# Cross-attention with mean and deviation: row maxima turned on VectorE, a one-column Exp behind the root, and score-first phases

## The chip, the cores and the metric

The kernel runs on one core of a Trainium2 chip. The time is device microseconds (us) from start to end of one execution; the median of three runs of the kernel before is 2730.78 us (2730.56 to 2732.72). A core has five engines that run side by side and meet at semaphores: TensorE (PE: matmuls, PEld: its weight loads), VectorE (DVE), ScalarE (ACT), GpSimd (POOL) and SyncE (SP, which issues the DMAs here).

## The reference

```
q = Wq x + bq;  k = Wk kv + bk;  v = Wv kv + bv        # 8 batches, 512 channels, 1024 positions, 16 heads of 32
attn = softmax(where(mask, (q/sqrt(32)) . k, -inf))     # per head: 1024 queries x 1024 keys
mean = attn @ v;   ex2 = attn @ (v*v)
std  = sqrt(relu(ex2 - mean*mean))
out  = (instance_norm(x) * std + mean) * mask           # float32 throughout
```

There are 8 x 16 = 128 heads, taken in 32 groups of four (128 channels a group). The softmax needs the largest score of each query ahead of the exponentials.

## The kernel before, in words

`project` computes q, k and v batch by batch and puts them into DRAM, q and k each as a high and a low part in the float32r format. `attend` then walks the 32 groups; groups 0 to 2 and the last are written out, the rest is a loop. Within a group, `j` counts the four heads.

A head has eight key tiles `kt` of 128 keys. For each key tile TensorE makes two score tiles (`scores`, L828: 128 keys by 512 queries, two halves of the queries), ScalarE turns each into `probs` by an Exp (L911), and TensorE multiplies `probs` with v and v squared into `pv` (`products`, L840). Beside this, TensorE makes the scores of the head two further on a second time, with queries as rows (`max_job`, L138: two matmuls of 512 columns), only to find each query's maximum; VectorE reduces each job to one column (`take_max`, L154). There are eight jobs in a head, one for 128 queries. The score matmul reads the negated maxima as two extra rows of q (high and low part), so `scores` of a head need them in place.

To bring the maxima from a column per job to rows, TensorE transposes an array of 128 x 8 by a matmul with an identity (`turn`, L145), VectorE splits the result into high and low rows (`take_rows`, L164 and L166), and two DMAs put them into q (`load_maxrow`, L125). For head j+1 that happens within head j.

The order is written out by hand. A head has three phases, with key tiles (0, 1, 2), (3, 4, 5) and (6, 7). In a phase TensorE alternates one max job and two score tiles, and then does the `products` of the phase before: 8 matmuls behind phase 0 (the two tiles left of the head before), 12 behind each other phase. Phase 1 begins with the `turn`. Score tiles go round three PSUM banks, so a score tile waits for the Exp of the tile that had its bank last. The last of the 64 tiles of a group is the exception: `bank_of` gives it bank 1 in place of bank 0, so it waits for the tile two before it, not three. Max jobs go round two pairs of banks; a job waits until the job two before it is reduced. One of these pairs also takes the softmax sums of the group before (`sums`, L854), which follow phase 2 of head 0; ScalarE copies them out (`take_sums`, L924) ahead of the Exps of head 1.

ScalarE has other work in head 0: for the group two back it squares the mean, normalises x, takes the relu (L941) and the root (`root`, L945). Exp and Sqrt need different activation tables; the table load is an instruction that stands ahead of the first user. VectorE adds the first three key tiles' `probs` (`add_first`, L995, two halves, behind the max jobs of phases 1 and 2); in head 2 it also inverts the sums of the group before. GpSimd adds the other five tiles and finishes the group two back.

Of the kernel before, what the change touches and what calls it, by code (L numbers as in the profile page):

```python
# [31 lines left out]
P = 128  # L32
# [19 lines left out]
class Maxima:  # L52
# [6 lines left out]
    JOBS = 8  # L59
    SUM_PAIR, TURN_PAIR = 0, 1  # L60

    def __init__(self, nc, ctx, T, scratch):
        GH = self.GH
        self.KT = T // P
        self.scratch = scratch

# [12 lines left out]
        self.negmax = sb("negmax", [P, 2, self.KT], F32)  # L79
        self.negmax_rows = sb("negmax_rows", [self.KT, 2, P], F32R)  # L80
        self.ones = sb("ones", [P, self.HD], F32)
        self.ident = sb("ident", [P, P], F32)
# [4 lines left out]
        self.ident_in = sem("ident_in")  # L87
# [4 lines left out]
        self.turned = sem("turned")  # L92
        self.rows_hi = sem("rows_hi")
# [4 lines left out]
    def constants(self, pool):  # L98

        pool.memset(self.k_sb[self.MASK_ROW:self.ROWS, :, :].bitcast(F32), 1.0).then_inc(self.ones_done, 1)  # L100
        pool.wait_ge(self.ones_done, 1)
        pool.memset(self.q_sb[self.MASK_ROW:self.ROWS, :, :].bitcast(F32), 1.0).then_inc(self.ones_done, 1)
        pool.wait_ge(self.ones_done, 2)
        pool.memset(self.ones[:, :], 1.0).then_inc(self.ones_done, 1)

# [14 lines left out]
    def load_maxrow(self, sp, g, j):  # L120
# [21 lines left out]
    def turn(self, pe, g, j, jobs):  # L142

        pe.wait_ge(self.max_taken, jobs)
        pe.transpose(self.qk_max[0:self.KT, self.TURN_PAIR, 0, 0:P], self.negmax[:, j % 2, :],  # L145
                     self.ident[:, :]).then_inc(self.turned, 1)

    def take_max(self, dve, g, j, n):
# [3 lines left out]
        if n == 0:  # L152
            wait(dve, self.turned, head - 1)
        dve.tensor_reduce(self.negmax[:, j % 2, n:n + 1], self.qk_max[:, (n + 1) % 2, :, :], AX_XY, ALU.max,  # L154
                          negate=True).then_inc(self.max_taken, 1)
# [32 lines left out]
def project(nc, x, kv, mask, wqT, bq, wkT, bk, wvT, bv, ident_in, scratch, norm_ab, mx):  # L188
# [13 lines left out]
    MAX0, TURN0, ROWS0, MAX1 = 2, 11, 11, 12  # L202
# [3 lines left out]
    with ExitStack() as ctx:  # L206
# [68 lines left out]
        def _(sp):  # L275
# [57 lines left out]
            sp.dma_start(mx.ident[:, :], ident_in).then_inc(mx.ident_in, 16)  # L333
# [106 lines left out]
        def _(dve):  # L440
# [84 lines left out]
            def first_heads(t):  # L525

                if MAX0 <= t < MAX0 + mx.KT:
                    mx.take_max(dve, 0, 0, t - MAX0)
                if t == ROWS0:
                    mx.take_rows(dve, 0, 0)  # L530
                if MAX1 <= t < MAX1 + mx.KT:
# [49 lines left out]
        def _(pe):  # L581
# [10 lines left out]
            def first_heads(t):  # L592
# [5 lines left out]
                if t == TURN0:  # L598
                    pe.wait_ge(mx.ident_in, 16)
                    mx.turn(pe, 0, 0, mx.JOBS)  # L600
                if MAX1 <= t < MAX1 + mx.KT:
                    if t == MAX1:
                        pe.wait_ge(mx.rows_done, 1)
# [32 lines left out]
def attend(nc, x, out, scratch, sum_rows, recip_rows, norm_ab, mx):  # L636
# [5 lines left out]
    TILES = ((0, 1, 2), (3, 4, 5), (6, 7))  # L642
    PHASES = len(TILES)
# [6 lines left out]
    with ExitStack() as ctx:  # L650
# [28 lines left out]
        ab = sb("ab", [P, 2], F32)  # L679
        score = psum("score", [P, 3, QH])  # L680
# [24 lines left out]
        std_done = sem("std_done")  # L705
        x_in = sem("x_in")
# [115 lines left out]
        def _(pe):  # L822
            def scores(g, j, kt, half):
                if kt == 0 and half == 0:
                    pe.wait_ge(maxrow_in[j], 32 * (g + 1))
# [32 lines left out]
            def body(g):  # L858
                for j in range(GH):
                    head = 4 * g + j  # L860
                    for p in range(PHASES):
                        if p == 1 and has_head(g, j + 1):
                            mx.turn(pe, g, j + 1,
                                    JOBS * (head + 2) + len(TILES[0]) if has_head(g, j + 2) else JOBS * HEADS)
                        for kt in TILES[p]:
                            if kt == 4:
                                scores(g, j, kt, 0)
                            if has_head(g, j + 2):
                                if kt == 1 and j == 1 and exists(g - 1):
                                    pe.wait_ge(sums_taken, 2 * g)  # L870
                                if kt == 4:
                                    pe.wait_ge(mx.rows_done, head + 2)
                                mx.max_job(pe, g, j + 2, kt)
                            if kt != 4:
                                scores(g, j, kt, 0)
                            scores(g, j, kt, 1)
# [14 lines left out]
        def _(act):  # L891
# [94 lines left out]
        def _(dve):  # L986
# [210 lines left out]
```

## Time and profile before

| | |
|---|---|
| median of three runs | 2730.78 us |
| the profiled execution | 2729.55 us, span 2727.7 us, granted TensorE clock 0.993 |
| busy share of the span | PE 96%, PEld 53%, DVE 75%, ACT 61%, POOL 68% |
| projection | to about 564 us |
| attention | from about 564 us to 2696 us, then the last group's tail |

Busy time of TensorE is that of pipelined matmuls whose ends are modelled: a matmul that starts late because its weights were loaded late still counts as busy, so the share doesn't show such losses. The chain of waits shows them: there each piece ends where the next begins, and the same pair of matmuls stands once with a short and once with a long time.

### The profile page before, as it was taken

To read this page: it belongs to the slowest core of one execution; us is meant where nothing else is said; L and a number is where in the kernel's file an instruction comes from. 1 tells how busy PE (TensorE), PEld (TensorE's weight loads), DVE (VectorE), ACT (ScalarE), POOL (GpSimd) and SP (SyncE) were. 2 spreads that over 40 slices of the span, in tenths; PEclk is the share of its full clock that TensorE was granted. 3 is DMA by queue.
4 is the path that set the end of the run, shared out by engine and by line. 5 is a ranking of instruction groups with operands and counts; after the bars stand their busy time and mean duration, and the time that the engine had idled before them with its cause. 6 is when DMAs were issued, how large, how long until landed. Compare 5 with 4: busy or idle time off the path is not lost.

```text
span 2727.7 us, 43785 instructions
## 1 busy us (share of the span) xinstructions
PE 2631.3 (96%) x11136; PEld 1432.5 (53%) x11136; DVE 2051.3 (75%) x2056; ACT 1664.7 (61%) x2948; POOL 1865.0 (68%) x790
## 2 busy tenths in 40 slices
PE   7999999989999999999999999999999999999995
PEld 5888888754444444444444444444444444444441
DVE  6555555568888888888888888888888788888885
ACT  4333333245666666666666666666666666666664
POOL 1000000047888888888888888888888888888882
PEclk9999999989999999999999999999999999999998
DMA  7666666522333333333333333333333333333332
GB/s 256 221 230 228 226 227 231 179 78 75 92 95 94 94 94 97 100 98 102 94 100 96 94 94 94 94 99 100 97 97 96 97 96 96 97 95 94 94 95 71
DMA packets 215444, 327.80 MB, mean 120 GB/s; under 512 B 83248, under 2 KB 135600, under 8 KB 215408
## 3 DMA queue, kind: packets, MB, share of 16 engines
q1 hardware_dynamic: 215408, 327.36, 40.6%
q8 instruction: 18, 0.29, 0.0%
q14 instruction: 18, 0.15, 0.0%
HBM read 190.65 MB, written 101.97 MB: 107 GB/s over the span
## 4 chain that ended last, share of the span: by engine, by line
PE 73%; issue 3%; ACT 2%; DMA 1%; DVE 0%; POOL 0%; ACTq 0%; SPq 0%; POOLq 0%; DVEq 0%
PE pv L840 34%; PE qk_max L138 19%; PE score L828 17%; PE qk_max L854 2%; ACT probs L911 1%; PE qk_max L145 1%; ACT L911 0%; DMA recip<-recip_rows 0%; DMA recip_rows<-recip_m 0%; ACTq L910 0%; POOL sq L1113 0%; POOLq L650 0%; SPq L779 0%; POOL mean_ L1112 0%; DMA v_sb_<-v_rows 0%
## 5 line engine op out<-in xcount | busy, mean ns | idle before, releaser
L911 ACT ACTIVATE probs<-score 128x512 f32<-128x512 f32 x2048 | 1069.0, 601 | 533.8 <-PE score L828 523.4
L154 DVE TENSOR_REDUCE negmax<-qk_max 128x1 f32<-128x1024 f32 x1024 | 1195.2, 1213 | 257.9 <-PE qk_max L138 257.9
L840 PE MATMUL pv<-probs,vv_sb 128*64 128x512 f32 x4096 | 963.4, 602 | 0.0
L1095 POOL TENSOR_TENSOR last<-last,probs 128x1024 f32<-128x1024 f32 x378 | 900.4, 2382 | 45.1 <-ACT probs L911 19.0
L1091 POOL TENSOR_TENSOR last<-probs 128x1024 f32<-128x1024 f32 x126 | 299.1, 2374 | 747.7 <-ACT probs L911 747.7
L138 PE MATMUL qk_max<-k_sb,q_sb 97*128 97x512 f32 x2048 | 704.6, 425 | 9.9 <-PEq L206 6.8
L828 PE MATMUL score<-q_sb,k_sb 99*128 99x512 f32 x2048 | 674.0, 405 | 36.0 <-ACT probs L911 36.0
L840 PEld LDWEIGHTS pv<-probs,vv_sb 128*64 128x64 f32 x4096 | 259.7, 136 | 484.8 <-issue 413.2
L138 PEld LDWEIGHTS qk_max<-k_sb,q_sb 97*128 97x128 f32 x2048 | 340.9, 189 | 304.8 <-issue 214.5
L828 PEld LDWEIGHTS score<-q_sb,k_sb 99*128 99x128 f32 x2048 | 386.1, 189 | 213.7 <-ACT probs L911 136.9
L995 DVE TENSOR_REDUCE first<-probs 128x512 f32<-128x1536 f32 x256 | 486.7, 1902 | 0.3 <-ACT probs L911 0.3
L1105 POOL TENSOR_TENSOR added<-last,first 128x1024 f32<-128x1024 f32 x126 | 298.8, 2372 | 22.0 <-POOL last L1095 20.9
L404 ACT ACTIVATE out_hi<-proj,bqk 128x512 fp32r<-128x512 f32 x128 | 88.2, 689 | 271.8 <-PE proj L586 245.0
L586 PE MATMUL proj<-in_hi,w_hi 128*128 128x512 f32 x512 | 201.1, 393 | 18.8 <-DVE in_lo L461 17.2
L487 DVE SCALAR_TENSOR_TENSOR out_lo<-proj,bqk,out_hi 128x512 fp32r<-128x512 f32 x128 | 95.7, 749 | 149.8 <-ACT out_hi L404 149.8
L586 PE MATMUL proj<-in_lo,w_hi 128*128 128x512 f32 x512 | 200.4, 391 | 0.0
L586 PE MATMUL proj<-in_hi,w_lo 128*128 128x512 f32 x512 | 200.3, 391 | 0.0
L918 ACT ACTIVATE pv_sb<-pv 128x512 f32<-128x512 f32 x128 | 76.7, 599 | 107.2 <-PE pv L840 107.0
L164 DVE CAST negmax_rows<-qk_max 8x128 fp32r<-8x128 f32 x128 | 35.6, 278 | 127.1 <-PE qk_max L145 127.1
L586 PEld LDWEIGHTS proj<-in_hi,w_hi 128*128 128x128 f32 x512 | 96.8, 189 | 39.9 <-issue 19.1
L495 DVE TENSOR_TENSOR v_sb<-proj,bv_sb 128x512 f32<-128x512 f32 x64 | 44.3, 692 | 87.1 <-PE proj L586 74.8
L586 PEld LDWEIGHTS proj<-in_hi,w_lo 128*128 128x128 f32 x512 | 96.8, 189 | 20.5
(70 smaller groups left out, 1755.3 us busy)
## 6 DMA issues: line engine op xcount, KB each, us to landing
q_sb<-q_hi SPq DMA_DIRECT2D x256, 128.0 KB
k_sb<-k_hi SPq DMA_DIRECT2D x256, 128.0 KB
raw<-x SPq DMA_DIRECT2D x32, 512.0 KB, 7.0
raw<-kv SPq DMA_DIRECT2D x32, 512.0 KB, 3.3
q_hi<-out_hi SPq DMA_DIRECT2D x32, 512.0 KB, 2.7
q_lo<-out_lo SPq DMA_DIRECT2D x32, 512.0 KB, 4.0
k_hi<-out_hi SPq DMA_DIRECT2D x32, 512.0 KB, 2.7
k_lo<-out_lo SPq DMA_DIRECT2D x32, 512.0 KB, 3.6
```

The costliest lines, as they stand in the source:

```text
L138: mm = pe.matmul(self.qk_max[:, (n + 1) % 2, half, :], self.q_sb[0:self.MAX_ROW, s, n * P:(n + 1) * P], self.k_sb[0:self.MAX_ROW, s, cols] ...
L154: dve.tensor_reduce(self.negmax[:, j % 2, n:n + 1], self.qk_max[:, (n + 1) % 2, :, :], AX_XY, ALU.max, negate=True).then_inc(self.max_take ...
L404: act.activation(out_hi[:, o % 2, half * HALF:(half + 1) * HALF], ps[t % BANKS][:, :], ACT.Identity, bias=bqk[:, n, o:o + 1]).then_inc(out ...
L487: dve.scalar_tensor_tensor(out_lo[:, o % 2, cols], ps[t % BANKS][:, :], bqk[:, n, o:o + 1], out_hi[:, o % 2, cols].bitcast(F32), ALU.add, ...
L586: mm = pe.matmul(ps[t % BANKS][:, :], lhsT, rhs, start=(n == 0), stop=(n == len(pairs) - 1))
L828: pe.matmul(score[:, bank_of(i), :], k_sb[0:ROWS, j, kt * P:(kt + 1) * P], q_sb[0:ROWS, j, halves()[half]], start=True, stop=True).then_in ...
L840: mm = pe.matmul(pv[64 * half:64 * half + 64, :], vv_sb[:, j, kt, :], probs[:, j % 2, kt, cols], start=(kt == 0), stop=(kt == KT - 1))
L911: act.activation(probs[:, j % 2, kt, cols], score[:, bank_of(i), :], ACT.Exp, scale=SCALE).then_inc(probs_ready, 1)
L995: dve.tensor_reduce(first3[:, j % 2, cols], probs[:, j % 2, 0:3, cols].rearrange("p k q -> p q k"), AX_X, ALU.add).then_inc(first_added, 1)
L1091: pool.tensor_tensor(last5[:, :], probs[:, j % 2, 3, :], probs[:, j % 2, 4, :], ALU.add).then_inc(last_added, 1)
L1095: pool.tensor_tensor(last5[:, :], last5[:, :], probs[:, j % 2, kt, :], ALU.add).then_inc(last_added, 1)
L1105: pool.tensor_tensor(added[:, j, :], last5[:, :], first3[:, j % 2, :], ALU.add).then_inc(totalled, 1)
```

## The change

There are three parts. First, the maxima are turned on VectorE: `take_max` writes plain maxima into a 128 x 32 array, `take_rows` makes the negated high part (a reduce over one element, rounded to float32r) and the negated low part (a reduce over two), and turns the array in 32 x 32 blocks. `load_maxrow` copies it in four DMAs of 16 rows of 128 bytes. TensorE's `turn`, the identity and its load are gone. `take_rows` of head j+2 now follows that head's own last `take_max`, in phase 2 of head j; in the projection, heads 0 and 1 both get theirs. Second, `root` ends with an Exp of one column. Third, a phase begins with one score tile, and max jobs stand between pairs of score tiles.

```diff
     def load_maxrow(self, sp, g, j):
         s = j % self.GH
         sp.wait_ge(self.rows_done, 4 * g + j + 1)
-        for n in range(2):
-            sp.dma_start(self.q_sb[self.MAX_ROW + n:self.MAX_ROW + n + 1, s, :].bitcast(F32).rearrange(
-                             "a (t q) -> a t q", q=P),
-                         self.negmax_rows[:, n, :].bitcast(F32)
+        for b in range(P // self.HD):
+            to = self.q_sb[self.MAX_ROW:self.ROWS, s, :].bitcast(F32).rearrange("a (n b c) -> a n b c", b=P // self.HD,
+                                                                               c=self.HD)
+            sp.dma_start(to[:, :, b, :], self.turned[b * self.HD:b * self.HD + 2 * self.KT, :]
                          ).then_inc(self.maxrow_in[s], 16)
...
-    def turn(self, pe, g, j, jobs):
-
-        pe.wait_ge(self.max_taken, jobs)
-        pe.transpose(self.qk_max[0:self.KT, self.TURN_PAIR, 0, 0:P], self.negmax[:, j % 2, :],
-                     self.ident[:, :]).then_inc(self.turned, 1)
...
     def take_rows(self, dve, g, j):
-        head = 4 * g + j
-        turned = self.qk_max[0:self.KT, self.TURN_PAIR, 0, 0:P]
-        dve.wait_ge(self.turned, head + 1)
-        if j:
-            dve.wait_ge(self.maxrow_in[j - 1], 32 * (g + 1))
-        dve.tensor_copy(self.negmax_rows[:, 0, :], turned).then_inc(self.rows_hi, 1)
-        dve.wait_ge(self.rows_hi, head + 1)
-        dve.tensor_tensor(self.negmax_rows[:, 1, :], turned, self.negmax_rows[:, 0, :].bitcast(F32),
-                          ALU.subtract).then_inc(self.rows_done, 1)
+        head, KT = 4 * g + j, self.KT
+        dve.wait_ge(self.max_taken, self.JOBS * (head + 1))
+        dve.tensor_reduce(self.maxima[:, self.HI:self.HI + KT].bitcast(F32R),
+                          self.maxima[:, self.MAX:self.MAX + KT].rearrange("p (n o) -> p n o", o=1),
+                          AX_X, ALU.max, negate=True).then_inc(self.parts_done, 1)
+        dve.wait_ge(self.parts_done, 2 * head + 1)
+        with self.nc.allow_low_precision(reason="the low part of a float32r pair"):
+            dve.tensor_reduce(self.maxima[:, self.LO:self.LO + KT].bitcast(F32R),
+                              self.maxima[:, :].rearrange("p (t n) -> p n t", n=KT)[:, :, 0:3:2],
+                              AX_X, ALU.add, negate=True).then_inc(self.parts_done, 1)
+        dve.wait_ge(self.parts_done, 2 * head + 2)
+        if not (isinstance(head, int) and head == 0):
+            last = j - 1
+            dve.wait_ge(self.maxrow_in[last % self.GH], 64 * (g + last // self.GH + 1))
+        dve.transpose(self.turned[:, :], self.maxima[:, :]).then_inc(self.rows_done, 1)
...
+    ORDER = ("SMSSMSSMS", "SMSSMSSMS", "SMSSMS")
...
                     for p in range(PHASES):
-                        if p == 1 and has_head(g, j + 1):
-                            mx.turn(pe, g, j + 1,
-                                    JOBS * (head + 2) + len(TILES[0]) if has_head(g, j + 2) else JOBS * HEADS)
-                        for kt in TILES[p]:
...
+                        n, job = 2 * TILES[p][0], TILES[p][0]
+                        for what in ORDER[p]:
+                            if what == "S":
+                                scores(g, j, n // 2, n % 2)
+                                n += 1
+                            else:
+                                if job == 1 and j == 1 and exists(g - 1):
                                     pe.wait_ge(sums_taken, 2 * g)
+                                if has_head(g, j + 2):
+                                    mx.max_job(pe, g, j + 2, job)
+                                job += 1
...
             def root(f):
                 act.wait_ge(relu_done, f + 1)
                 act.activation(std, sq[:, :], ACT.Sqrt).then_inc(std_done, 1)
+                act.activation(table[:, :], ones[:, 0:1], ACT.Exp).then_inc(table_back, 1)
...
                     for p in range(PHASES):
-                        if p == 1 and has_head(g, j + 1):
-                            mx.take_rows(dve, g, j + 1)
                         if has_head(g, j + 2):
                             for n in TILES[p]:
                                 mx.take_max(dve, g, j + 2, n)
+                            if p == PHASES - 1:
+                                mx.take_rows(dve, g, j + 2)
                         if p:
                             add_first(g, j, p - 1)
```

TensorE, phase 2 of the fourth head of a group, in the loop, before (`qk_max` is a max job, `score` a score tile, `pv` the products):

```order
L138 MATMUL qk_max<-k_sb,q_sb 128x512 [waits max_taken]
L138 MATMUL qk_max<-k_sb,q_sb 128x512
L41 REGISTER_ALU
L828 MATMUL score<-q_sb,k_sb 128x512 [waits probs_ready]
L41 REGISTER_ALU
L828 MATMUL score<-q_sb,k_sb 128x512 [waits probs_ready]
L41 REGISTER_ALU
L138 MATMUL qk_max<-k_sb,q_sb 128x512 [waits max_taken]
L138 MATMUL qk_max<-k_sb,q_sb 128x512
L41 REGISTER_ALU
L828 MATMUL score<-q_sb,k_sb 128x512 [waits probs_ready]
L41 REGISTER_ALU
```

and the same place now:

```order
L830 MATMUL score<-q_sb,k_sb 128x512 [waits probs_ready]
L41 REGISTER_ALU
L139 MATMUL qk_max<-k_sb,q_sb 128x512 [waits max_taken]
L139 MATMUL qk_max<-k_sb,q_sb 128x512
L41 REGISTER_ALU
L830 MATMUL score<-q_sb,k_sb 128x512 [waits probs_ready]
L41 REGISTER_ALU
L830 MATMUL score<-q_sb,k_sb 128x512 [waits probs_ready]
L41 REGISTER_ALU
L139 MATMUL qk_max<-k_sb,q_sb 128x512 [waits max_taken]
L139 MATMUL qk_max<-k_sb,q_sb 128x512
L41 REGISTER_ALU
```

The first score tile has moved ahead of the first max job, and one score tile in place of two stands behind the last max job; between the second and the fourth score tile there is now as before the third tile and one max job.

VectorE at the end of a head, in the loop, before (`negmax<-qk_max` is one `take_max`, `first<-probs` one `add_first`):

```order
L154 TENSOR_REDUCE negmax<-qk_max 128x1 [waits max_ready]
L151 REGISTER_ALU
L154 TENSOR_REDUCE negmax<-qk_max 128x1 [waits max_ready]
L995 TENSOR_REDUCE first<-probs 128x512 [waits probs_ready]
L151 ISA
L154 TENSOR_REDUCE negmax<-qk_max 128x1 [waits turned,max_ready]
```

and the same place now, in the second head of a group:

```order
L149 TENSOR_REDUCE maxima<-qk_max 128x1 [waits max_ready]
L146 REGISTER_ALU
L149 TENSOR_REDUCE maxima<-qk_max 128x1 [waits max_ready]
L155 ISA
L156 TENSOR_REDUCE maxima<-maxima 128x8 [waits max_taken]
L159 ISA
L161 TENSOR_REDUCE maxima<-maxima 128x8 [waits parts_done]
L164 REGISTER_ALU
L168 STREAM_TRANSPOSE turned<-maxima 128x32 [waits maxrow_in2,parts_done]
L994 TENSOR_REDUCE first<-probs 128x512 [waits probs_ready]
L146 REGISTER_ALU
L149 TENSOR_REDUCE maxima<-qk_max 128x1 [waits rows_done,max_ready]
```

Three short instructions, each waiting for the one before it, now stand between the last `take_max` of a head and its second `add_first`; the two of before stood at the start of phase 1.

ScalarE around the root in the loop, before:

```order
L945 ACT_TABLE_LOAD
L945 ACTIVATE std<-sq 128x1024 [waits relu_done]
L924 ACTIVATE sum_sb<-qk_max 128x512 [waits sums_ready,sums_stored]
L924 ACTIVATE sum_sb<-qk_max 128x512 [waits sums_ready]
L911 ACT_TABLE_LOAD [waits score_ready,totalled]
L911 ACTIVATE probs<-score 128x512 [waits pv_done]
```

and now:

```order
L943 ACT_TABLE_LOAD
L943 ACTIVATE std<-sq 128x1024 [waits relu_done]
L944 ACT_TABLE_LOAD
L944 ACTIVATE table<-ones 128x1
L922 ACTIVATE sum_sb<-qk_max 128x512 [waits sums_ready,sums_stored]
L922 ACTIVATE sum_sb<-qk_max 128x512 [waits sums_ready]
L909 ACTIVATE probs<-score 128x512 [waits score_ready,totalled,pv_done]
```

The load of the Exp table has moved from behind the two copies of the sums, where it waited for a score, to ahead of them, where it waits for nothing but the root. In the last group's tail there are two roots with no Exp between them; before they shared one Sqrt load.

## Rows read from the trace of the kernel before

**Rows 1.** The page, part 1: busy time and share of the span by engine.

```profile
PE 2631.3 (96%) x11136; PEld 1432.5 (53%) x11136; DVE 2051.3 (75%) x2056; ACT 1664.7 (61%) x2948; POOL 1865.0 (68%) x790
```

**Rows 2.** Chain that ended last, one whole head: start us, us, what.

```profile
1066.10 0.66 PE qk_max L138 x2
...
1068.18 0.64 PE qk_max L138 x2
...
1069.29 1.87 PE pv L840 x8
1071.16 0.20 PE qk_max L145
1071.36 0.47 PE qk_max L138 x2
...
1074.39 2.73 PE pv L840 x12
1077.12 0.67 PE qk_max L138 x2
...
1079.20 2.73 PE pv L840 x12
```

**Rows 3.** The same chain, phase 2 of a group's fourth head.

```profile
1092.90 0.67 PE qk_max L138 x2
...
1094.33 0.60 ACT probs L911
...
1095.47 2.73 PE pv L840 x12
```

**Rows 4.** The same chain, from the sums through phase 0 of head 1.

```profile
1047.51 1.90 PE qk_max L854 x16
...
1053.46 1.87 PE pv L840 x8
```

**Rows 5.** The same chain, phase 1 of a group's head 0.

```profile
1103.33 0.20 PE qk_max L145
...
1106.64 1.43 PE pv L840 x5
```

**Rows 6.** ScalarE's timeline: start us, us, engine, line, operation, tiles.

```profile
1045.72 1.28 ACT L945 ACT_TABLE_LOAD   x1
1047.01 1.06 ACT L945 ACTIVATE std<-sq 128x1024 f32<-128x1024 f32 x1
1048.57 0.60 ACT L924 ACTIVATE sum_sb<-qk_max 128x512 f32<-128x512 f32 x1 [0.50 <-PE qk_max L854]
...
1050.05 1.28 ACT L911 ACT_TABLE_LOAD   x1
...
1067.03 3.15 ACT L911 ACTIVATE probs<-score 128x512 f32<-128x512 f32 x6 [2.75 <-PE score L828]
```

**Rows 7.** VectorE's timeline from phase 2 of one head to phase 0.

```profile
1077.82 2.36 DVE L154 TENSOR_REDUCE negmax<-qk_max 128x1 f32<-128x1024 f32 x2 [0.61 <-PE qk_max L138]
1080.09 1.91 DVE L995 TENSOR_REDUCE first<-probs 128x512 f32<-128x1536 f32 x1
1082.62 3.49 DVE L154 TENSOR_REDUCE negmax<-qk_max 128x1 f32<-128x1024 f32 x3 [0.62 <-PE qk_max L138]
```

**Rows 8.** Groups by shape, short VectorE instructions: busy us, mean ns, idle before.

```profile
L166 DVE TENSOR_TENSOR negmax_rows<-qk_max,negmax_rows 8x128 fp32r<-8x128 f32 x128 | 35.6, 278 | 4.4
L1025 DVE TENSOR_REDUCE recip_m<-recip_mask 128x32 f32<-128x64 f32 x32 | 7.1, 220 | 5.4 <-DVE recip_mask L1022 5.2
L475 DVE COPY sums<-sum 128x4 f32 x6 | 1.0, 159 | 0.0
```

**Rows 9.** SyncE's own waits: total us, times, longest us.

```profile
SPq L125 <- DVE negmax_rows L166: 750.1, 127, 12.1
```

**Rows 10.** The same chain, a score behind products, and the last root.

```profile
2665.38 0.44 PE score L828
...
2720.80 1.07 ACT std L945
```

More of the change, by code:

```diff
@@ L59 @@
     JOBS = 8
-    SUM_PAIR, TURN_PAIR = 0, 1
+    SUM_PAIR = 0
+    HI, LO, MAX = 0, 8, 16
     def __init__(self, nc, ctx, T, scratch):
@@ L65, in __init__ @@
         self.scratch = scratch
+        self.nc = nc
         def sb(name, shape, dt):
@@ L78, in __init__ @@
         self.k_sb = sb("k_sb", [P, GH, T], F32R)
-        self.negmax = sb("negmax", [P, 2, self.KT], F32)
-        self.negmax_rows = sb("negmax_rows", [self.KT, 2, P], F32R)
+        self.maxima = sb("maxima", [P, self.HD], F32)
+        self.turned = sb("turned", [P, self.HD], F32)
         self.ones = sb("ones", [P, self.HD], F32)
-        self.ident = sb("ident", [P, P], F32)
         self.qk_max = psum("qk_max", [P, 2, 2, self.QH])
@@ L86, in __init__ @@
         self.ones_done = sem("ones_done")
-        self.ident_in = sem("ident_in")
         self.qk_in = [sem(f"qk_in{i}") for i in range(GH)]
@@ L91, in __init__ @@
         self.max_taken = sem("max_taken")
-        self.turned = sem("turned")
-        self.rows_hi = sem("rows_hi")
+        self.maxima_clear = sem("maxima_clear")
+        self.parts_done = sem("parts_done")
         self.rows_done = sem("rows_done")
@@ L104, in constants @@
         pool.memset(self.ones[:, :], 1.0).then_inc(self.ones_done, 1)
+        pool.memset(self.maxima[:, :], 0.0).then_inc(self.maxima_clear, 1)
     def load_qk(self, sp, g, j):
@@ L152, in take_max @@
         if n == 0:
-            wait(dve, self.turned, head - 1)
-        dve.tensor_reduce(self.negmax[:, j % 2, n:n + 1], self.qk_max[:, (n + 1) % 2, :, :], AX_XY, ALU.max,
-                          negate=True).then_inc(self.max_taken, 1)
+            wait(dve, self.rows_done, head)
+        dve.tensor_reduce(self.maxima[:, self.MAX + n:self.MAX + n + 1], self.qk_max[:, (n + 1) % 2, :, :], AX_XY,
+                          ALU.max).then_inc(self.max_taken, 1)
     def take_rows(self, dve, g, j):
-        head = 4 * g + j
-        turned = self.qk_max[0:self.KT, self.TURN_PAIR, 0, 0:P]
-        dve.wait_ge(self.turned, head + 1)
-        if j:
-            dve.wait_ge(self.maxrow_in[j - 1], 32 * (g + 1))
-        dve.tensor_copy(self.negmax_rows[:, 0, :], turned).then_inc(self.rows_hi, 1)
-        dve.wait_ge(self.rows_hi, head + 1)
-        dve.tensor_tensor(self.negmax_rows[:, 1, :], turned, self.negmax_rows[:, 0, :].bitcast(F32),
-                          ALU.subtract).then_inc(self.rows_done, 1)
+        head, KT = 4 * g + j, self.KT
[13 more added lines that the diff above has]
+        dve.transpose(self.turned[:, :], self.maxima[:, :]).then_inc(self.rows_done, 1)
 TILES_PER_GROUP = 64
@@ L185, in before_in_bank, with project @@
     return at
-def project(nc, x, kv, mask, wqT, bq, wkT, bk, wvT, bv, ident_in, scratch, norm_ab, mx):
+def project(nc, x, kv, mask, wqT, bq, wkT, bk, wvT, bv, scratch, norm_ab, mx):
     B, C, T = x.shape
@@ L200, in project @@
     TPB = 2 * TILES + TT
-    MAX0, TURN0, ROWS0, MAX1 = 2, 11, 11, 12
+    MAX0, ROWS0, MAX1, ROWS1 = 2, 11, 12, 21
     assert TPB % BANKS == 0 and CT == 4 and NH == 2
@@ L525, in first_heads @@
             def first_heads(t):
+                if t == MAX0:
+                    dve.wait_ge(mx.maxima_clear, 1)
                 if MAX0 <= t < MAX0 + mx.KT:
@@ L530, in first_heads @@
                     mx.take_rows(dve, 0, 0)
+                if t == ROWS1:
+                    mx.take_rows(dve, 0, 1)
                 if MAX1 <= t < MAX1 + mx.KT:
@@ L679, in attend @@
         ab = sb("ab", [P, 2], F32)
+        table = sb("table", [P, 1], F32)
         score = psum("score", [P, 3, QH])
@@ L705, in attend @@
         std_done = sem("std_done")
+        table_back = sem("table_back")
         x_in = sem("x_in")
@@ L824, in scores @@
                 if kt == 0 and half == 0:
-                    pe.wait_ge(maxrow_in[j], 32 * (g + 1))
+                    pe.wait_ge(maxrow_in[j], 64 * (g + 1))
                 i = 2 * KT * j + 2 * kt + half
@@ L1152, in _, with cross_attention @@
             variance(LAST - 1)
-def cross_attention(nc, x, kv, mask, wqT, bq, wkT, bk, wvT, bv, ident_in, out):
+def cross_attention(nc, x, kv, mask, wqT, bq, wkT, bk, wvT, bv, out):
     B, C, T = x.shape
@@ L1168, in cross_attention @@
         mx = Maxima(nc, ctx, T, scratch)
-        project(nc, x, kv, mask, wqT, bq, wkT, bk, wvT, bv, ident_in, scratch, norm_ab, mx)
+        project(nc, x, kv, mask, wqT, bq, wkT, bk, wvT, bv, scratch, norm_ab, mx)
         attend(nc, x, out, scratch, sum_rows, recip_rows, norm_ab, mx)
@@ L1188 @@
         "bv": np.ascontiguousarray(L0_xattn_bv),
-        "identity": np.eye(P, dtype=np.float32),
     }
```

16 lines of the change are left out of this document (removed).

## The prediction

> **What bounds the kernel now.** I read the page first: TensorE is busy for 96% of the span, with VectorE at 75% and GpSimd at 68% [rows 1]. A busy TensorE may still lose time between matmuls, so the chain of waits came next, in order of time over one group of the loop. It runs on TensorE nearly without a break, so each loss there is a loss of the kernel, and each is read as a long piece against a short one. A pair of matmuls that follows its like takes 0.47 us (0.235 for one). The first pair behind the products takes 0.66 to 0.67 [rows 2, 3]: 0.20 more, since its weights come late. The third max job of phase 0 takes 0.64 [rows 2]. It waits until VectorE has reduced the first: that reduction starts 0.04 behind the job, and the job it releases can start 1.56 later, 1.60 in all, while two pairs of score tiles and a max job between them fill 1.40. So the loss is 0.2.
>
> By the starts in [rows 2], phase 0 takes 3.19 ahead of its products, phase 1 3.23, phase 2 2.08. The products take 1.87, 2.73 and 2.73. Three places are longer. Phase 2 of a group's fourth head takes 1095.47 - 1092.90 = 2.57 [rows 3]: its last score tile waits for the Exp of the second tile. Phase 0 of the second head runs from 1047.51 + 1.90 = 1049.41 to 1053.46, 4.05 [rows 4]: ScalarE's root with its two table loads stands ahead of the Exps [rows 6]. Phase 1 of head 0 takes 3.31 [rows 5].
>
> **Maxima turned on VectorE: TensorE's side.** 128 turns go. The turn shows at 0.20 [rows 2], but the pair behind it then takes 0.47, so the two together take 0.67, as a pair without a turn does: the turn stands where the late weights would. Taking it away gives back next to nothing by itself.
>
> **Score-first phases.** A single score tile behind the products took 0.44 [rows 10]; I take 0.43 (0.235 + 0.20). Phases 0 and 1 become 0.43, five pairs of 0.467, the 0.20 for the third max job (its distance from the first job is as before), and 0.235: 3.20. Phase 2 becomes 0.43 + 3 x 0.467 + 0.235 = 2.07. Per head that is +0.01 - 0.03 - 0.01 = -0.03. With 126 heads that still carry max jobs: **-4 us**. Head 0's phase 1 falls from 3.31 to 3.20, 0.08 more than counted, as ScalarE, with its first score 0.24 earlier, is through with the mean's square before the products end; 30 times: **-2 us**.
>
> **The last tile of a group.** From [rows 3]: the second Exp ends at 1094.33 + 0.60, which is 2.03 into the phase; the tile's matmul (0.235, ending at 2.57) starts 0.30 later. Now the first score ends at 0.43 and its Exp is out of the way when the second score ends, at 0.43 + 0.467 + 0.235 = 1.13. That one's Exp starts 0.04 later and ends at 1.77; the last tile starts at 2.07 and the phase ends at 2.30. TensorE would have come there at 1.83, so 0.24 of the wait stays. The gain is 0.27, in 31 groups: **-8 us**.
>
> **The Exp behind the root.** Count from the start T of phase 2 of head 0. Exps follow at 0.53 (3.15 for six, [rows 6]), the second not before its score: they start at 0.47, 1.17, 1.70 and 2.22, and the last ends at 2.82. Then come a table load (1.29 to the next start, [rows 6]), the root (1.06) and, new here, the second load (1.29), until 6.48. The one-column Exp isn't in the trace. An operation of 512 columns takes 0.60 and one of 1024 1.06 [rows 6], so the part without columns is 0.14; bounds 0 and 0.60, I take 0.15. The sums end on TensorE at 2.07 + 2.73 + 1.90 = 6.70, their first half before that, so neither copy waits long any more: they end at 7.80. The first Exp ends at 8.40 and the fourth score can start at 8.70 (TensorE would be there at 8.53); the fifth waits for the second Exp until 9.23; with a max job and the last score the phase ends at 10.16, 3.46 from the sums' end against 4.05. The gain is 0.6 in the 30 groups with a root: **-18 us**. The max job that takes the sums' bank waits for the copies, now 0.5 later than before; at 8.05 it is just not late.
>
> What the load costs is the point here. Its rows show 1.28 us with the next operation 0.01 behind it. The Trainium skill, "ScalarE: Activation LUTs", section "What ACT_TABLE_LOAD costs", says that a switch of sets takes the load of about 1283 ns and a drain of about 1380 on top, 2.66 us in all. The trace shows the load and no drain at either of the two loads of a group. By that page the sum would lose its largest term (a rival below).
>
> **VectorE's side.** The two operations of before cost 0.28 each, at the start of phase 1, where VectorE has time. The three new ones stand where it has least: between the last reduction of phase 2 and the first of phase 0. There VectorE sat idle for 0.62 ahead of 1082.62 [rows 7]; work that isn't held up starts about 0.08 before its predecessor's end (1077.82 + 2.36 = 1080.18 against 1080.09), so about 0.69 is free. The new operations have no row. The short ones there are take 0.16 (4 columns) and 0.22 (64 in, 32 out) [rows 8]; I take 0.16, 0.17 and 0.19. A wait of VectorE for itself costs 4.4 / 128 = 0.03 in the old pair and 5.2 / 28 = 0.19 at the other reduce [rows 8]. With three waits of 0.03 the three take 0.62: covered, by 0.07. Bounds: 0.45 (the shortest row, no waits), nothing; 1.35 (0.22, 0.22, 0.34 for a turn as slow as twice the short ones, three waits of 0.19), 0.66 late. I take **0**, since the old pair, in the same place of the code, had the short wait. The second and third head of a group are exposed to it (62 phases); the fourth head's last tile leaves 0.24 more (31 phases), and behind head 0 stand the sums.
>
> **DMAs.** Four issues in place of two a head. SyncE stood waiting for the rows 127 times, 750.1 us in all, 5.9 a head [rows 9], and the rows are now ready about a phase before it asks. Their landing has some ten us until the next head's first score. So this costs nothing; if that cover went, each late us would be one in 128 heads.
>
> **The tail.** The first of the last two roots puts a load and the one-column Exp ahead of the copies of the last sums: 1.29 + 0.15. The last root starts at 2720.80, right behind the relu [rows 10], with Sqrt's table still there; now it is not: 1.29. Both are on the path to the end: **+3 us**. The Exp behind the last root lies beside the last products and the store.
>
> **Sum.** -4 - 2 - 8 - 18 + 3 = -29, from the profiled execution's 2729.55: about 2700. That execution is 1.2 below the median of the runs, so the forecast is 2701 us.
>
> **Rivals.**
> 1. VectorE becomes late at the head's seam. The third max job of phase 0 then waits for a reduction that starts late, and all behind it with it. For it: only 0.07 is left, and the waits could be of the long kind; the order shows an instruction of the sequencer's own ahead of each. Against it: the old pair's 0.03. At 0.66 late it costs 62 x 0.66 + 31 x 0.42 = 54: 2755 us, slower than before. It decides from 0.40 late (three operations with their waits at 1.1 us), where 62 x 0.40 + 31 x 0.16 = 29 eats the gain.
> 2. The Exp's and the last tile's waits don't shrink, for ScalarE's releases come otherwise than I worked out, and only the small terms are left: -6 + 3, 2728 us, no change. Against it: both waits have ScalarE in the chain by name [rows 3, 6].
> 3. A table load holds the engine for about as long again, once more than half of it was hidden behind the wait for the sums (0.50 idle ahead of the copy, [rows 6]). Then the copies end 1.4 later and with them the max job and the Exps: 30 x 1.4 + 3 = 45 more, 2745 us. The rows of both loads speak against it.
> By the page named above, rival 3 is what happens.
> 4. VectorE's late by a little, 0.1 to 0.3: 2709 to 2724.
>
> **How the numbers follow.** The forecast has 0.70, with a range of its own of 2690 to 2710 (the small terms, and 0.1 late at the seam, 8 us). Rival 4 has 0.14, rival 1 0.07, rival 2 0.07, rival 3 0.02. A change within 0.2% (5.5 us) can't be told from none here. Faster: 0.70, 0.14, and a little of rival 2: 0.85. Same: 0.07. Slower: rivals 1 and 3, less what of rival 1 ends near the old time: 0.08. The range is 2686 to 2722: it takes in most of rival 4, and leaves out rivals 1 to 3 with 0.16.
>
> **What would show it.** In the changed profile's chain, a head's phases at 3.20, 3.20 and 2.07; phase 2 of the fourth head at 2.30; the phase behind the sums at about 3.5, with the second table load ending before the copies. In VectorE's timeline, three short operations of 0.5 to 0.65 in all, and the first reduction of a head still waiting for TensorE. If that reduction starts right behind the second `add_first`, with no idle time, and the third max job of phase 0 takes over 0.7, rival 1 is at work. If the copies of the sums start more than 0.3 behind the one-column Exp's load, rival 3 is.

## The result, and the profile after

| | before | after |
|---|---|---|
| median of four runs each | 2730.67 us (2729.52 to 2732.72) | 2684.92 us (2684.81 to 2686.83) |
| ratio | | 0.9833, 95% interval 0.9816 to 0.985 |
| span of the profiled execution | 2727.7 us | 2683.0 us |
| start of the first `sums` | 648.46 | 645.48 |
| start of the `sums` in the last group | 2646.51 | 2599.65 |

The change makes the kernel 45.8 us faster. The forecast was 29 us faster, 2701, with a range from 2686: the direction and the places were right, the gain was more than half as large again. The starts of the first `sums` and of those in the last group cut the span into three parts, and they say where the 44.7 us between the two spans lie: 3.0 before the first, 43.9 in the 30 group periods between them (1998.05 to 1954.17, 1.46 a group), and 2.2 lost behind (81.19 to 83.35). This last part still holds three heads of the last group, which gain 1.2; behind the very last `sums`, those of the last group itself, 3.4 are lost (31.60 to 34.98).

The first row of the page after answers to [rows 1]. TensorE is busy for nearly the whole span now, and VectorE does a little more work.

```profile
PE 2617.3 (98%) x11008; PEld 1432.4 (53%) x11008; DVE 2057.0 (77%) x2184; ACT 1686.4 (63%) x2983; POOL 1865.2 (70%) x791
```

The chain of waits of the changed kernel, from the sums through phase 0 of head 1, is the piece that answers to [rows 4] (start us, us, what):

```profile
1036.36 1.85 PE qk_max L856 x16
1038.21 0.43 PE score L830
...
1039.57 0.47 PE qk_max L139 x2
1040.04 0.65 PE score L830 x2
...
1041.40 1.87 PE pv L842 x8
```

The phase takes 1041.40 - 1038.21 = 3.19, and no piece of ScalarE is left in it. What remains of its wait is in the second pair of score tiles, 0.65 where the other phases have 0.49. The 4.05 of before was read 0.05 too short. In the kernel before, the chain leaves TensorE behind the sums for ScalarE's copy, so its 1.90 for the sums runs beyond their end. TensorE's own timeline of before has the sums at

```profile
1047.44 1.92 PE L854 MATMUL qk_max<-added,ones 128*32 128x512 f32 x16
```

They end at 1049.36, 1.85 behind the start of the chain's piece (1047.51, [rows 4]), as in the changed kernel, and the phase took 4.10. Sums and phase together went from 5.95 (1047.51 to 1053.46) to 5.04 (1036.36 to 1041.40).

The same chain over one head answers to [rows 2], and over phase 2 of the fourth head and phase 1 of head 0 to [rows 3, 5]:

```profile
1053.96 0.43 PE score L830
1054.39 0.47 PE qk_max L139 x2
...
1056.28 0.62 PE qk_max L139 x2
...
1057.14 1.87 PE pv L842 x8
1059.01 0.43 PE score L830
...
1062.20 2.73 PE pv L842 x12
1064.92 0.43 PE score L830
...
1066.99 2.73 PE pv L842 x12
...
1072.90 1.87 PE pv L842 x8
...
1080.68 0.43 PE score L830
...
1083.00 2.73 PE pv L842 x12
...
1090.79 0.43 PE score L830
...
1093.97 1.43 PE pv L842 x5
```

Every phase opens with the 0.43 of a single score tile behind products. (The view ends at 1095, within the last piece.) The lengths ahead of the products are read as differences of starts:

| us ahead of the products | before | forecast | after |
|---|---|---|---|
| the sums and phase 0 behind them (head 1) | 5.95 | 5.36 | 5.04 |
| phase 0 of heads 2 and 3 | 3.19, 3.17 | 3.20 | 3.18 |
| phase 0 of head 0 | 3.26 | 3.20 | 3.19 |
| phase 1 of heads 1 to 3 | 3.23 | 3.20 | 3.18, 3.19 |
| phase 1 of head 0 | 3.31 | 3.20 | 3.18 |
| phase 2 of heads 1, 2 and 0 | 2.08 | 2.07 | 2.07 |
| phase 2 of the fourth head | 2.57 | 2.30 | 2.32 |

ScalarE's timeline from the new load on, behind the root, answers to [rows 6]:

```profile
1036.69 1.28 ACT L944 ACT_TABLE_LOAD   x1
1037.99 0.20 ACT L944 ACTIVATE table<-ones 128x1 f32<-128x1 f32 x1
1038.10 1.07 ACT L922 ACTIVATE sum_sb<-qk_max 128x512 f32<-128x512 f32 x2
1039.05 3.04 ACT L909 ACTIVATE probs<-score 128x512 f32<-128x512 f32 x6
```

The Exp table's load is over before the sums end on TensorE (1038.21), so the copies and the Exps follow without a break. The two copies take 1.07 together, and the first Exp starts at 1039.05, which is 0.12 before the copies end.

VectorE's timeline at the seam of two heads answers to [rows 7]:

```profile
1050.10 2.36 DVE L149 TENSOR_REDUCE maxima<-qk_max 128x1 f32<-128x1024 f32 x2 [0.60 <-PE qk_max L139]
1052.49 0.16 DVE L156 TENSOR_REDUCE maxima<-maxima 128x8 fp32r<-128x8 f32 x1
1052.69 0.17 DVE L161 TENSOR_REDUCE maxima<-maxima 128x8 fp32r<-128x16 f32 x1
1052.89 0.21 DVE L168 STREAM_TRANSPOSE turned<-maxima 128x32 f32<-128x32 f32 x1
1053.03 1.88 DVE L994 TENSOR_REDUCE first<-probs 128x512 f32<-128x1536 f32 x1
1054.90 3.49 DVE L149 TENSOR_REDUCE maxima<-qk_max 128x1 f32<-128x1024 f32 x3
```

The three new operations fill the time from 1052.46 to 1053.03, 0.57. The idle time of 0.62 ahead of the first reduction of a head is gone, and still that reduction starts 0.04 behind its max job (1054.39 + 0.47 = 1054.86), as it did before. It is just on time, and only a test can say by how much. SyncE waits for the turned rows in all for less time, since they are ready earlier ([rows 9]):

```profile
SPq L128 <- DVE turned L168: 532.8, 95, 11.8
```

In the tail the chain of waits shows both loads that the forecast counted ([rows 10]):

```profile
2655.53 1.28 ACT L944
...
2674.84 1.28 ACT L943
```

### The profile page after: what moved, and what is told of

The parts are those of the page before. It is cut to its first block, busy times and chain, and to the rows that moved or that the text cites. A ratio compares the mean times of both kernels' runs of the same rounds, so it can differ in the third digit from the quotient of the medians.

```text
span 2683.0 us, 44159 instructions
## 1 busy us (share of the span) xinstructions
PE 2617.3 (98%) x11008; PEld 1432.4 (53%) x11008; DVE 2057.0 (77%) x2184; ACT 1686.4 (63%) x2983; POOL 1865.2 (70%) x791
## 4 chain that ended last, share of the span: by engine, by line
PE 76%; issue 1%; DMA 1%; ACT 0%; DVE 0%; POOL 0%; SPq 0%; POOLq 0%; ACTq 0%; DVEq 0%
PE pv L842 34%; PE score L830 21%; PE qk_max L139 19%; PE qk_max L856 2%; DMA recip<-recip_rows 0%; DMA recip_rows<-recip_m 0%; POOL sq L1112 0%; POOL mean_ L1111 0%; SPq L128 0%; POOLq L650 0%; SPq L781 0%; DVE maxima L149 0%; DMA v_sb_<-v_rows 0%; ACT sq L939 0%; DMA recip_mask<-mask_rows 0%
## 5 line engine op out<-in xcount | busy, mean ns | idle before, releaser
L149 DVE TENSOR_REDUCE maxima<-qk_max 128x1 f32<-128x1024 f32 x1024 | 1195.5, 1219 | 317.6 <-PE qk_max L139 317.3
L909 ACT ACTIVATE probs<-score 128x512 f32<-128x512 f32 x2048 | 1103.8, 602 | 462.6 <-PE score L830 433.7
L830 PE MATMUL score<-q_sb,k_sb 99*128 99x512 f32 x2048 | 765.7, 424 | 10.4 <-PEq L207 6.1
L139 PE MATMUL qk_max<-k_sb,q_sb 97*128 97x512 f32 x2048 | 669.3, 408 | 1.7 <-DMA k_sb<-mask_bias_rows 1.7
L139 PEld LDWEIGHTS qk_max<-k_sb,q_sb 97*128 97x128 f32 x2048 | 369.6, 190 | 101.5 <-DVE maxima L149 46.1
L590 PEld LDWEIGHTS proj<-in_lo,w_hi 128*128 128x128 f32 x512 | 96.5, 189 | 20.2
```

The costliest lines, as they stand in the source:

```text
L139: mm = pe.matmul(self.qk_max[:, (n + 1) % 2, half, :], self.q_sb[0:self.MAX_ROW, s, n * P:(n + 1) * P], self.k_sb[0:self.MAX_ROW, s, cols] ...
L149: dve.tensor_reduce(self.maxima[:, self.MAX + n:self.MAX + n + 1], self.qk_max[:, (n + 1) % 2, :, :], AX_XY, ALU.max).then_inc(self.max_ta ...
L590: mm = pe.matmul(ps[t % BANKS][:, :], lhsT, rhs, start=(n == 0), stop=(n == len(pairs) - 1))
L830: pe.matmul(score[:, bank_of(i), :], k_sb[0:ROWS, j, kt * P:(kt + 1) * P], q_sb[0:ROWS, j, halves()[half]], start=True, stop=True).then_in ...
L909: act.activation(probs[:, j % 2, kt, cols], score[:, bank_of(i), :], ACT.Exp, scale=SCALE).then_inc(probs_ready, 1)
```

## The experiments

Two questions were open. First, why is the gain larger than the sum: does one term hold the surplus, or is each of the three parts worth more than its term, or do they depend on each other? Second, how near is VectorE to being late, and what would that cost (rival 1 of the prediction)? All ratios are against the kernel before, run on the same chip between the others.

**The parts taken apart.** The changed kernel without the Exp behind the root:

```diff
-                act.activation(table[:, :], ones[:, 0:1], ACT.Exp).then_inc(table_back, 1)
```

> The changed kernel without the one-column Exp behind the root, so that the Exp table is loaded behind the copies of the sums again. Theory A (the Exp's term was mis-sized: TensorE's phase behind the sums was 4.05 us before and is 3.19 now, in 30 groups, less 2.8 us of loads in the tail): that phase goes back to about 4.1 us, the time to 2685 + 30 x 0.9 - 2.8 = about 2709 us. Rival (the Exp's term was 0.6 as forecast, and the missing 8 us came from the order of the phases): 2685 + 18 - 3 = 2700 us.

Measured: 2718.89 us, 0.9956 (0.9942 to 0.997), slower than every theory had it. The chain of waits of this kernel, from the sums on, shows why:

```profile
1108.89 1.90 PE qk_max L856 x16
...
1112.72 0.61 ACT probs L909
...
1113.37 0.98 PE score L830 x2
...
1115.07 1.87 PE pv L842 x8
```

With the table load late again, score-first makes the sums and this phase 6.18 us, longer than the 5.95 of before. The fourth and fifth score tile, which wait for the first and second Exp, now follow each other directly (0.98 for the two); in the old order a max job stood between them and covered the second wait. So the order needs the early load. The Exp is worth 33 us in the new order (45.8 less the 12.8 that are left without it).

The kernel before with the Exp alone:

```diff
                 act.activation(std, sq[:, :], ACT.Sqrt).then_inc(std_done, 1)
+                act.activation(table[:, :], ones[:, 0:1], ACT.Exp).then_inc(table_back, 1)
```

> The kernel before with the one-column Exp behind the root alone. Theory A (the gain is on ScalarE and does not need the new order): the phase behind the sums falls from 4.05 to about 3.2 us in 30 groups, the tail grows by 2.8: 2731 - 25 + 3 = about 2708 us. Rival (with the max job first, the copies of the sums, now later, hold up the second max job, and the Exp gains nothing without the score-first order): 2725 to 2733 us.

Measured: 2711.23 us, 0.9926 (0.9913 to 0.994), a gain of 20.4, near the 23 expected. The chain of waits of this kernel behind the sums:

```profile
1047.35 0.60 ACT sum_sb L926
...
1047.99 0.73 PE qk_max L138 x2
```

In the old order the second max job, which takes the bank of the sums, comes early in the phase and waits for ScalarE's copies. That is what is left here. In the new order the same job comes one score tile later and takes 0.47.

The changed kernel with the old order of score tiles and max jobs:

```diff
-    ORDER = ("SMSSMSSMS", "SMSSMSSMS", "SMSSMS")
+    ORDER = ("MSSMSSMSS", "MSSSMSMSS", "MSSMSS")
```

> The changed kernel with the phases in the order of before (max job first, key tile 4 as before), the maxima turned on VectorE and the one-column Exp kept. Theory A (the order is worth the last tile of a group, 0.25 us in 31 groups, and 0.02 to 0.15 us in the other phases): phase 2 of the fourth head back at 2.57 us, time about 2685 + 8 + 6 = 2699 us, range 2695 to 2703. Rival (the order is worth nothing outside the last tile): 2693 us.

Measured: 2698.48 us, 0.9879 (0.9864 to 0.9894), as expected. The order is worth 12.6 us once the Exp is there (45.8 less 33.2). Its chain shows the same wait for the copies.

The turn alone, that is, both edits above at once:

```diff
-    ORDER = ("SMSSMSSMS", "SMSSMSSMS", "SMSSMS")
+    ORDER = ("MSSMSSMSS", "MSSSMSMSS", "MSSMSS")
...
-                act.activation(table[:, :], ones[:, 0:1], ACT.Exp).then_inc(table_back, 1)
```

> The kernel before with only the maxima turned on VectorE: order of before, no one-column Exp. Theory A (TensorE's turn stood where the late weights would, so little comes back: 0.04 us a head, and 2 us in the projection): 2724 us, range 2720 to 2728. Rival (the turn's 0.20 us comes back 128 times): 2705 us. If VectorE's three operations were late at the head's seam in this order, it would be slower than 2731.

Measured: 2718.73 us, 0.9954 (0.994 to 0.9967), a gain of 12.9: more than I gave it. The sums with the phase behind them (5.96) and the last tile (2.57) are as before; what shrinks is phase 1, to 3.18, and both phases of head 0, from 3.26 and 3.31 to 3.17 and 3.19. For phase 1 the reason stands in VectorE's timeline of the kernel before, here of head 0:

```profile
1103.98 0.28 DVE L166 TENSOR_TENSOR negmax_rows<-qk_max,negmax_rows 8x128 fp32r<-8x128 f32 x1
1104.19 3.46 DVE L154 TENSOR_REDUCE negmax<-qk_max 128x1 f32<-128x1024 f32 x3
```

and, beside it, the chain of waits of the kernel before:

```profile
1103.53 0.47 PE qk_max L138 x2
...
1105.45 0.73 PE qk_max L138 x2
```

The first max job ends at 1104.00, but VectorE is at the second operation of the rows' split, and reduces it from 1104.19, 0.19 behind. The third job, which waits for that reduction, takes 0.73. With the turn on VectorE nothing stands there. The chain of waits of the kernel with the turn alone, at the same place:

```profile
1165.67 0.67 PE qk_max L139 x2
...
1167.76 0.64 PE qk_max L139 x2
```

and its VectorE timeline:

```profile
1166.38 3.52 DVE L149 TENSOR_REDUCE maxima<-qk_max 128x1 f32<-128x1024 f32 x3 [1.55 <-PE qk_max L139]
```

The reduction starts 0.04 behind the job's end (1166.34), and the third job takes 0.64. In phase 1 of the other heads of before the reduction was 0.09 behind (it starts at 1071.92; its job, in [rows 2], ends at 1071.83). In phase 0 of head 0 it was 0.13 behind (1098.99 against 1098.86) and is 0.04 behind with the turn alone (1161.34 against 1161.30), though VectorE stood idle ahead of it in both. The traces differ there: in the loop of the kernel before, a register instruction of VectorE's sequencer, which itself waits for the job, stands 0.08 ahead of this reduction, and with the turn on VectorE none does.

These four kernels and the changed one make a table of what the parts give (us less than before):

| | old order | new order |
|---|---|---|
| turn | 12.9 | 12.8 |
| turn and Exp | 33.2 | 45.8 |
| Exp without the turn | 20.4 | not run |

The turn and the Exp add up. With the turn in place, the order adds nothing without the Exp (it gains at the last tile of a group and loses about as much behind the sums), and 13 us with it; the order alone was not run.

**How near VectorE is to being late.** Behind the turn of every head, VectorE reduces a tile of constants that nobody reads, of 192 columns and, in a second kernel, of 640:

```diff
         dve.transpose(self.turned[:, :], self.maxima[:, :]).then_inc(self.rows_done, 1)
+        dve.tensor_reduce(self.idle_out[:, :], self.idle[:, :], AX_X, ALU.max)
```

> The changed kernel with one more VectorE operation behind the turn of each head: a reduce of 192 constant elements, about 0.35 us, that nothing reads. Theory A (VectorE's reductions follow each other without a gap at the head's seam, so its margin there is used up and the third max job of phase 0 waits for whatever is added): about 0.28 us more in phase 0 of the third and fourth head, about 0.1 in the first, 0 in the second; 31 x (2 x 0.28 + 0.1) = 20 us, 2705 us. Rival (there is still slack, as TensorE's own order sets the third job's wait): 2685 us.

> As the run before, with 640 elements, about 0.82 us (0.75 with the overlap). Theory A: 0.7 us more in phase 0 of the third and fourth head, 0.5 in the first, 0 in the second, where the sums give time: 31 x (1.4 + 0.5) = 59 us, 2744 us, slower than the kernel before (the forecast's rival 1, put in by hand). Rival (the head is bound elsewhere and takes it up): under 2700 us.

Measured: 2698.75 us, 0.988 (0.9865 to 0.9895), and 2742.95 us, 1.0043 (1.003 to 1.0057), the latter slower than the kernel before. VectorE's timeline of the first:

```profile
1125.58 0.31 DVE L172 TENSOR_REDUCE idle_out<-idle 128x1 f32<-128x192 f32 x1
1125.81 1.92 DVE L998 TENSOR_REDUCE first<-probs 128x512 f32<-128x1536 f32 x1
```

and of the second:

```profile
1135.28 0.78 DVE L172 TENSOR_REDUCE idle_out<-idle 128x1 f32<-128x640 f32 x1
1135.97 1.92 DVE L998 TENSOR_REDUCE first<-probs 128x512 f32<-128x1536 f32 x1
```

The added operation moves what follows by 0.23 and 0.69. The chains of waits, from the start of phase 2 of one head to the products of the next, are for the first kernel

```profile
1121.72 0.43 PE score L834
...
1129.89 1.87 PE pv L846 x8
```

and for the second

```profile
1131.42 0.43 PE score L834
...
1140.04 1.87 PE pv L846 x8
```

The stretch goes from 7.98 (1064.92 to 1072.90 above) to 8.17 and 8.62: 0.19 and 0.64 late. So 0.04 to 0.05 was left of the free time. Head 0's seam, behind the fourth head's last tile, has more room and loses 0.02 and 0.48. Times 62 and 31 that is 12.4 and 54.6; between the first `sums` and those in the last group the two kernels take 12.0 and 53.7 more than the changed one. The rest of 13.8 and 58.0 lies mostly before the first `sums`, which come at 650.1 and 650.3 (below).

**The 0.2 of the third max job.** VectorE reduces only one of the two halves of a job, so that half of the keys are left out of the maximum:

```diff
-        dve.tensor_reduce(self.maxima[:, self.MAX + n:self.MAX + n + 1], self.qk_max[:, (n + 1) % 2, :, :], AX_XY,
+        dve.tensor_reduce(self.maxima[:, self.MAX + n:self.MAX + n + 1], self.qk_max[:, (n + 1) % 2, 0, :], AX_X,
```

> The changed kernel with each maximum taken over 512 of the 1024 keys (the other half of the keys is left out of the maximum). A reduction then takes about 0.7 us in place of 1.22, so the third max job of phases 0 and 1 needs not wait for the first's. Theory A (0.16 us of each of these two phases is the wait for VectorE): 126 x 0.32 = 40 us less, 2645 us. Rival (the long third job is a late weight load, as behind the products, not a wait): 2685 us.

Measured: 2650.16 us, 0.9704 (0.9689 to 0.9719). The chain of waits shows the third job of a phase at

```profile
1110.11 0.43 PE score L830
...
1112.43 0.47 PE qk_max L139 x2
...
1113.13 1.87 PE pv L842 x8
```

and the phase at 3.02 in place of 3.18, in seven of the eight phases 0 and 1 of a group; the phase behind the sums stays at 3.19, since it waits for ScalarE. 7 x 0.16 x 31 = 35 us, and 34.8 were measured. So the third job's longer time is a wait for VectorE's reduction, as the prediction read it, and it is the largest wait for another engine left in the loop. The 0.20 that each of the twelve phases of a group loses at its first score tile (0.43 in place of 0.235) is more in all, and no run takes it away.

**The last tile of a group.** The changed kernel with the last score tile's bank taken in turn like all others:

```diff
-    return 1 if i == TILES_PER_GROUP - 1 else i % 3
+    return i % 3
```

> The changed kernel with the last of a group's 64 score tiles in its own bank in turn (bank 0, not 1), so that it waits for the tile three before it; the next group's first tile then waits for it, behind the products. Theory A (what is left of the last tile's wait is the second Exp of the phase): phase 2 of the fourth head 2.07 in place of 2.32, 31 x 0.25 = 8 us, 2677 us. Rival (the wait moves to the first tile of the next group, or VectorE at the seam, without the 0.25 us there, is late by 0.1 to 0.2): 2681 to 2686 us.

Measured: 2677.10 us, 0.9803 (0.9789 to 0.9816), 7.8 less than the changed kernel. Its chain of waits has phase 2 of the fourth head at

```profile
1078.44 0.43 PE score L830
...
1080.52 2.73 PE pv L842 x12
```

2.08, about like the others, and 31 x 0.25 = 7.8. The same edit in the kernel before:

> The kernel before with score banks taken as i%3 for every group of heads, nothing else. Theory A (the 4th head's phase 2 of 2.56 in place of 2.08 us is a wait for a score bank that its last reader holds, whatever the order): 31 x 0.48 = 14.9 us less, 2716 us (2714 to 2719), ratio 0.9945. Rival (the wait moves on to the next head's phase 0, as VectorE and ScalarE are late by as much): 2724 to 2731 us, ratio 0.997 to 1.0.

Measured: 2713.97 us, 0.9941 (0.9927 to 0.9955), 16.9 less. The phase goes from 2.57 to 2.08, and nothing behind it grows; between the first `sums` and those in the last group 14.4 us go, for 14.9 expected. So this wait comes from the bank alone, and half of it was still to be had.

**A version that beats both.** The changed kernel with the banks in turn, and without the Exp in the tail's two roots, where no Exp follows that matters:

```diff
-    return 1 if i == TILES_PER_GROUP - 1 else i % 3
+    return i % 3
...
-            def root(f):
+            def root(f, tail=False):
...
-                act.activation(table[:, :], ones[:, 0:1], ACT.Exp).then_inc(table_back, 1)
+                if not tail:
+                    act.activation(table[:, :], ones[:, 0:1], ACT.Exp).then_inc(table_back, 1)
...
-            root(LAST - 1)
+            root(LAST - 1, tail=True)
...
-            root(LAST)
+            root(LAST, tail=True)
```

> The changed kernel with two more edits: score banks taken as i%3 for every group of heads, and no one-column Exp in the two roots of the tail. Theory A (each edit works where the chain of waits shows its place, and they don't touch each other): the banks alone measured 7.8 us under the changed kernel; the tail's two roots gave back 2.2 us of 81.19 to 83.35, two loads of 1.28 us = 2.6 stand there. So 2677.1 - 2.4 = 2674.7 us (2673 to 2676), 0.9792 of the kernel before. Rival (the tail's roots are not on the chain, the 2.2 us are the tail's new order): 2677 us, 0.9801.

Measured: 2674.64 us, 0.9795 (0.9782 to 0.9808), as theory A has it; the rival's 2677 lies above all five runs (2673.91 to 2675.96), though the two intervals overlap. From the `sums` in the last group to the end it takes 79.7 us, against 82.7 with the banks alone: two loads of 1.28 and the Exp account for the 3.0.

## Why the prediction was right, and where it failed

**Right.** The chain of waits was read rightly: all the places that shrank were named, each with its releaser, and the direction with 0.85. Phases came out at 3.18, 3.19 and 2.07 (3.20, 3.20 and 2.07 forecast), the last tile at 2.32 (2.30), the tail behind the very last `sums` at +3.4 (+3). VectorE's seam stayed at no cost with 0.04 to 0.05 left, where 0.07 was worked out; the three operations took 0.57, not 0.62, and the free time was 0.62, not 0.69. Of the two signs named for rival 1, one came (the first reduction of a head follows `add_first` with no idle time) and one did not (the third max job takes 0.62, not over 0.7). Rival 1's mechanism and price hold: its formula gives 62 x 0.64 + 31 x 0.40 = 52 at 0.64 late, and 53.7 were measured. It didn't happen only because the waits of VectorE for itself were the short ones. The long kind, 0.19, was no measure for them: the kernel puts a no-op of its own ahead of that other reduce in the loop (`settled_wait`), and in the four groups outside the loop, which have none, the trace shows 0.03 there too. Rival 3 fell: the operation behind either load starts 0.01 to 0.02 after it (1045.72 + 1.28 against 1047.01 in [rows 6], 1036.69 + 1.28 against 1037.99 above). The Trainium skill, "ScalarE: Activation LUTs", section "What ACT_TABLE_LOAD costs", puts a drain of about 1380 ns on each switch; these rows show none.

**Failed: the term of the Exp behind the root.** The prediction wrote "the phase ends at 10.16, 3.46 from the sums' end against 4.05. The gain is 0.6". It was 0.91 in the group shown; over all groups with a root (0.92 in 28 of them, 1.23 in two) it is 28 us, not 18. By the same count from T (the start of phase 2 of head 0, 1031.56): the second load ended at 6.41, not 6.48 (its own terms add up to 6.46); the copies ended at 7.61, not 7.80; the first Exp started at 7.49, not 7.80. The sum laid ScalarE's operations end to end, by their single durations of 0.60. In fact each starts about 0.1 before the one ahead of it ends: the two copies take 1.07, not 1.20, and the Exp begins 0.12 inside the second. [rows 6] had this in it: six Exps in 3.15, where six of 0.60 are 3.60 (I used that row for the Exps, but not for the copies). The Trainium skill says it too, in "ScalarE: Activation LUTs", section "What ACT_TABLE_LOAD costs": activations that follow one another overlap by about 93 ns. The rows agree: 0.09 between the Exps of [rows 6], 0.12 to 0.13 at the copies. With the Exp 0.31 earlier, the fifth score tile starts at 8.89, not 9.23, the phase ends at 9.84, not 10.16, and it is as short as its neighbours.

**Failed: "Taking it away gives back next to nothing by itself."** For TensorE's own instruction this holds: without it the first pair of phase 1 takes 0.67, as much as turn and pair before. But the turn's other half was on VectorE, and there the split of the rows made the first reduction of phase 1 late, by 0.05 in three heads and 0.15 in head 0 more than the usual 0.04. I had put the two operations down as standing "where VectorE has time", without setting the reduction's start against its job's end. The turn alone gives 12.9 us, where the small terms of the forecast had 6 for turn and order together. That head 0's phase 1 came out near 3.20, as forecast, was luck: it did so for this reason, not by the earlier square of the mean, since in the old order with the square where it was it is 3.19 too.

**The gap, added up.** Of the 16.8 us that the forecast is short: 10 are the Exp (28 for 18), 4 the other phases (10 for 6, summed over the groups by the starts of TensorE's pieces), 3 the stretch before the first `sums`, and 1 that the medians are 45.8 apart and the profiled spans 44.7; the last tile gave 0.7 less than forecast, and the tail cost 0.4 more. The cause of the 3 before the first `sums` stays open. The seven kernels with the changed kernel's projection and nothing added to VectorE reach them between 644.7 and 647.1 us, the three with the projection of before between 647.8 and 649.8, which speaks for the turn's move; the two with the added operation come at 650.1 and 650.3.

Last, the forecast added the parts as if each were worth its own term. The table above shows that the order's worth depends on the Exp: it is nothing without it and 13 us with it. The sums for rival 4 were a little high: by rival 1's formula 0.1 to 0.3 late cost 6 to 20 us, which is 2707 to 2721.

## What to carry to other kernels

Lay operations of one engine in a sum by the starts of a run of them in the timeline, not by their single durations: 0.1 us at each joint moved a wait by half its size. Before an operation is called free, set the start of what follows it against the end of what that waits for: 0.04 is on time, 0.19 was a loss that the chain of waits showed only as a longer piece of TensorE. And where two edits touch the same wait, measure them apart and together: an order that helps behind an early release can hurt behind a late one.

## What the runs showed of the hardware

The group of the turn's own operations in the changed kernel (busy us, mean ns, idle before):

```profile
L168 DVE STREAM_TRANSPOSE turned<-maxima 128x32 f32<-128x32 f32 x128 | 27.2, 212 | 9.9
```

A turn of 128 x 32 on VectorE takes 212 ns, little more than the 0.16 us of a reduce of 8 columns, and at the seam shown above `add_first` behind it starts 0.14 after its start. A wait of VectorE for its own last operation costs 0.03 us there, and 0.08 (9.9 / 128) ahead of the turn in the mean. So a chain of three such steps, each depending on the last, costs 0.57 us in all.
